# Attention outputs as values times transposed weights, four heads in four column quarters

**Trace summary.** The page is one execution under the profiler, slowest core; times in us unless marked ns, Lnnn a source line. Parts: engine busy times, 40 slices in busy tenths (PEclk is TensorE's granted clock), DMA queues, the critical chain, the costliest instruction groups (busy, mean ns, idle before and its releaser), DMA issues. The chain is left out here.

```text
span 2493.9 us, 39286 instructions
## 1 busy us (share of the span) xinstructions
PE 2177.1 (87%) x12450; PEld 1558.0 (62%) x12451; DVE 1246.9 (50%) x2853; ACT 684.6 (27%) x1600; POOL 843.4 (34%) x840
## 2 busy tenths in 40 slices
PE   1888988885999999499999999999999846788786
PEld 1666666662556555388888888888888722333332
DVE  5787787753223222246666666666666601121212
ACT  2222222212222222244443333443434101111110
POOL 4455555531333333213333344333332211212111
PEclk9999999997999999569999999999999868899898
DMA  7222222213222232411111111122110079999994
GB/s 264 77 85 84 84 84 84 67 43 114 93 94 94 91 95 71 130 52 52 52 52 53 52 53 52 58 75 74 52 52 18 18 262 352 357 351 363 351 356 111
DMA packets 132104, 306.91 MB, mean 123 GB/s; under 512 B 37554, under 2 KB 45746, under 8 KB 123764
## 3 DMA queue, kind: packets, MB, share of 16 engines
q1 hardware_dynamic: 105076, 252.29, 29.2%
q0 software_dynamic: 26880, 52.68, 7.6%
HBM read 244.75 MB, written 62.33 MB: 123 GB/s over the span
## 5 line engine op out<-in xcount | busy, mean ns | idle before, releaser
L1501 POOL DMA_INDIRECT list<-attn_pair,attn_pos x192 | 201.8, 1051 | 385.5 <-DVE attn_pos L1618 331.9
L947 PE MATMUL routed_gu_ps<-first_ffn_wgu,routed_xT 128*128 x576 | 262.6, 599 | 0.0
L1410 ACT ACTIVATE attn_pr<-attn_score_ps,attn_nmax 128x128 f32<-128x128 f32 (+1 forms) x512 | 172.9, 420 | 218.1 <-DVE attn_nmax L1538 218.1
L309 PE MATMUL attn_ffn_ps<-attn_xnT_high,attn_wgu_high 128*128 128x256 f32 x704 | 208.9, 297 | 2.6 <-DVE attn_hT_low L1630 2.6
L1301 PEld LDWEIGHTS attn_out_ps<-attn_v,attn_prT 128*128 128x128 f32 x1536 | 192.9, 202 | 19.8 <-issue 12.4
L1301 PE MATMUL attn_out_ps<-attn_v,attn_prT 128*128 128x33 f32 x1536 | 197.9, 282 | 5.0 <-DVE attn_prT L1543 4.3
L309 PE MATMUL attn_ffn_ps<-attn_xnT_low,attn_wgu_high 128*128 128x256 f32 x704 | 200.1, 284 | 0.0
L309 PE MATMUL attn_ffn_ps<-attn_xnT_high,attn_wgu_low 128*128 128x256 f32 x704 | 199.9, 284 | 0.0
L1868 PE MATMUL routed_y_ps<-routed_wdn_a,routed_hT 128*64 128x512 f32 (+1 forms) x192 | 113.2, 737 | 82.6 <-DVE routed_hT L1941 82.6
L947 PEld LDWEIGHTS routed_gu_ps<-first_ffn_wgu,routed_xT 128*128 128x128 f32 x576 | 105.4, 193 | 105.4 <-issue 105.4
L1538 DVE TENSOR_REDUCE attn_nmax<-attn_score_ps 128x2 f32<-128x256 f32 (+1 forms) x256 | 130.7, 552 | 80.5 <-PE attn_score_ps L1274 80.0
(11 more groups left out here) (255 smaller groups left out, 4948.5 us busy)
## 6 DMA issues: line engine op xcount, KB each, us to landing
routed_wgu_a<-in_w_gu SPq DMA_DIRECT2D x32, 1408.0 KB, 12.6
routed_wgu_b<-in_w_gu SPq DMA_DIRECT2D x32, 1408.0 KB, 15.9
wkv_x<-in_x SPq DMA_DIRECT2D x32, 512.0 KB, 3.9
attn_y<-y SPq DMA_DIRECT2D x32, 512.0 KB, 6.0
routed_wdn_a<-in_w_down SPq DMA_DIRECT2D x32, 512.0 KB, 7.3
routed_wdn_b<-in_w_down SPq DMA_DIRECT2D x32, 512.0 KB, 9.3
wkv_vT<-in_ctxT SPq DMA_DIRECT2D x16, 512.0 KB, 4.2
xn<-wkv_xn SPq DMA_DIRECT2D x16, 512.0 KB, 3.4
```

The lines of the kernel that those rows point to most:

```text
L309: ins = nc.tensor.matmul(out, a[i], b[j], start=start and n == 0, stop=stop and n == 2)
L947: ins = nc.tensor.matmul(gu_ps[t.s % 2][:], xT[t.s % 2][:, k, :], wgu[:, bass.ds(e, 1), k, :].rearrange("p a n -> p (a n)"), start=(k == 0 ...
L1410: nc.scalar.activation(pr[u % 2][:, a, j:2 * j + 1, :].rearrange("p k t -> p (k t)"), score_ps[:, a, j * P:(2 * j + 1) * P], ACT.Exp, bias ...
L1501: nc.gpsimd.indirect_dma_start(io["list1"], bass.IndirectOffsetOnAxis(ap=pos[b.s][:, j, k:k + 1], axis=0), pair[b.s][:, j, k, :], None, bo ...
```

**Old kernel.**

| | us |
|---|---|
| median of 3 runs (lowest, highest) | 2500.52 (2496.55, 2511.55) |
| the profiled execution: its own time, its span | 2495.66, 2493.9 |
| TensorE matmul busy, of the span | 2177.1 (87%) |
| VectorE busy | 1246.9 (50%) |
| GpSimd busy | 843.4 (34%) |
| ScalarE busy | 684.6 (27%) |

**Task.**

```python
x = x + jnp.tanh(g_xattn[0]) * _L0_xattn_ref(16, 256, 512, w, u, _layernorm(x), ctx_2048)   # a scan
x = x + jnp.tanh(g_ffn[0]) * _L0_ffn_ref(_layernorm(x), ...)      # 8 experts, top 2, and a shared one
x = x + jnp.tanh(g_xattn[1]) * _L1_xattn_ref(_layernorm(x), ctx_2048, ctx_2048)
x = x + jnp.tanh(g_ffn[1]) * _L1_ffn_ref(_layernorm(x), ...)      # 64 experts, top 6, and a shared one

# _L1_xattn_ref(query, key, value); the 256 tokens are one chunk, so this is
scores = jnp.einsum('bhqd,bhkd->bhqk', q, k) * SCALE              # 16 heads of 32
scores = jnp.where(causal, -jnp.inf, scores)
p = jnp.exp(scores - scores.max(-1, keepdims=True))
out = jnp.einsum('bhqk,bhkd->bhqd', p / p.sum(-1, keepdims=True), v)
```

**Modification.** The value products change sides: 32 value channels of a head are the weights and its turned exponentials stream, so that the result has channels on partitions; four heads go to four quarters of the array's columns. The sums are made in the same way, with a block of 32 columns of ones as the weights. ScalarE copies both results to SBUF, TensorE turns them back in four transposes, and VectorE divides as before. All this happens once for four heads. The turned keys now come from the host by a DMA, the ones beside the values and GpSimd's copy go, the turned exponentials have four buffers for two, and GpSimd's stores of a batch's lists come one turn later, two a unit.

```diff
-USES = UNITS + 2
+USES = UNITS + 1
+GROUPS = HEADS // 4
...
-        v1 = [m.sb(f"v1_{s}", [P, TJ, HEADS, D + 1]) for s in range(2)]
...
-        prT = [m.sb(f"prT_{n}", [P, 2, 3, P]) for n in range(2)]
-        rden = m.sb("rden", [P, 4 * TJ])
+        prT = [m.sb(f"prT_{n}", [P, 2, 3, P]) for n in range(4)]
+        outT = [m.sb(f"outT_{n}", [P, 2 * T]) for n in range(2)]
+        ones = m.sb("ones", [P, D])
+        rden = m.sb("rden", [P, TJ, HEADS])
...
             @block.sync
...
+                    sp.dma_start(kT[b.s][:].rearrange("p k t -> p (k t)"),
+                                 io["ctxT"][bass.ds(b.i, 1)].rearrange("a p n -> (a p) n")).then_inc(k_in[b.s], 16)
...
             @block.tensor
...
-                def pre(b, n):
-                    if n == 0:
-                        pe.wait_ge(norm1.done_s, 2 * b.i + 2)
-                        to_channels(q_tok, use_pre(b, 0))
-                    else:
-                        pe.wait_ge(ctx_in[b.s], 16 * (b.round + 1))
-                        to_channels(ctx[b.s], use_pre(b, 1))
+                def pre(b):
+                    pe.wait_ge(norm1.done_s, 2 * b.i + 2)
+                    to_channels(q_tok, use_pre(b))
...
-                def values(b, u):
+                def values(b, g):
                     for bank in range(2):
-                        pe.wait_ge(tr_ev[bank], use(b, u) + 1)
...
-                    for a in range(2):
-                        h = 2 * u + a
-                        for j in range(TJ):
-                            at0 = ((h % 4) * TJ + j) * (D + 1)
-                            for k in range(j + 1):
-                                ins = nc.tensor.matmul(out_ps[:, at0:at0 + D + 1], prT[u % 2][:, a, j + k, :],
-                                                       v1[b.s][:, k, h, :], start=(k == 0), stop=(k == j))
-                    if u % 2:
-                        ins.then_inc(pv_s, 1)
+                        pe.wait_ge(tr_ev[bank], use(b, 2 * g + 1) + 1)
...
+                    wait(pe, out_ev, GROUPS * b.i + g)
+                    for at0 in (0, T):
+                        for k in range(TJ):
+                            for n in range(4):
+                                h = 4 * g + n
+                                v = ctx[b.s][:, k, h * D:(h + 1) * D] if at0 == 0 else ones[:]
+                                ins = nc.tensor.matmul(out_ps[n * D:(n + 1) * D, at0 + k * P:at0 + T], v,
+                                                       prT[h // 2 % 4][:, h % 2, 2 * k:k + 2, :].rearrange("p k t -> p (k t)"),
+                                                       start=(k == 0), stop=(k == TJ - 1), tile_position=(0, n * D))
+                    ins.then_inc(pv_s, 1)
+
+                def back(b, g):
+
+                    pe.wait_ge(outT_s, GROUPS * b.i + g + 1)
+                    for j in range(2 * TJ):
+                        ins = nc.tensor.transpose(out_ps[:, j * P:(j + 1) * P], outT[g % 2][:, j * P:(j + 1) * P], c.ident[:])
+                    ins.then_inc(back_s, 1)
...
-                def down(b, j):
+                def down(b, j, between=None):
                     pe.wait_ge(freed, FB1 * b.i + TJ + M1 + j + 1 + (j == 0))
                     for k in range(M1):
+                        if k == 2 and between:
+                            back(between, GROUPS - 1)
...
                             scores(b.after(), 0)
-                        if PRE_AT <= u < PRE_AT + 2 and not b.last:
-                            pre(b.after(), u - PRE_AT)
+                        if u and u % 2 == 0:
+                            back(b, u // 2 - 1)
+                        if u == PRE_AT and not b.last:
+                            pre(b.after())
...
-                        values(b, u)
+                        if u % 2:
+                            values(b, u // 2)
...
-                    if not b.first:
-                        down(b.before(), 0)
+                    if b.first:
+                        back(b, GROUPS - 1)
+                    else:
+                        down(b.before(), 0, b)
...
             @block.scalar
...
+                def out_copy(b, g):
+                    act.wait_ge(pv_s, GROUPS * b.i + g + 1)
+                    nc.scalar.copy(outT[g % 2][:], out_ps[:]).then_inc(outT_s, 1)
...
             @block.gpsimd
...
                 def turn(b):
-                    if not b.first:
-                        norm2.pool(nc, pool, b.before())
-                    if not b.last:
-                        merge(b.after())
-                        norm1.pool(nc, pool, b.after())
-                        values(b.after())
-                    if not b.first:
-                        scatter(b.before())
+                    for u in range(UNITS):
+                        if u == 0 and not b.first:
+                            norm2.pool(nc, pool, b.before())
+                        if u in (1, 2) and not b.last:
+                            merge(b.after(), (u - 1,))
+                        if u == PRE_AT - 1 and not b.last:
+                            norm1.pool(nc, pool, b.after())
+                        if b.third:
+                            scatter(b.before().before(), u)
...
             @block.vector
...
                 def outputs(b, g):
 
-                    dve.wait_ge(pv_s, UNITS // 2 * b.i + g + 1)
-                    o = out_ps[:, 0:4 * TJ * (D + 1)].rearrange("p (h j d) -> p j h d", j=TJ, d=D + 1)
-                    r = rden[:].rearrange("p (j h) -> p j h", j=TJ)
-                    v.reciprocal(r, o[:, :, :, D]).then_inc(out_c, 1)
-                    dve.wait_ge(out_c, UNITS // 2 * b.i + g + 1)
-                    v.tensor_tensor(at[:, :, 4 * g:4 * g + 4, :], o[:, :, :, 0:D],
-                                    r.unsqueeze(3).to_broadcast([P, TJ, 4, D]), ALU.mult).then_inc(out_ev, 1)
+                    dve.wait_ge(back_s, GROUPS * b.i + g + 1)
+                    o, sums = (out_ps[:, at0:at0 + T].rearrange("p (j h d) -> p j h d", j=TJ, d=D) for at0 in (0, T))
+                    v.reciprocal(rden[:, :, 4 * g:4 * g + 4], sums[:, :, :, 0]).then_inc(out_c, 1)
+                    dve.wait_ge(out_c, GROUPS * b.i + g + 1)
+                    v.tensor_tensor(at[:, :, 4 * g:4 * g + 4, :], o,
+                                    rden[:, :, 4 * g:4 * g + 4].unsqueeze(3).to_broadcast([P, TJ, 4, D]), ALU.mult).then_inc(out_ev, 1)
```

More of the change, by code:

```diff
@@ L1132, in attention_phase @@
         ctx_in = [m.sem(f"ctx_in{s}") for s in range(2)]
+        k_in = [m.sem(f"k_in{s}") for s in range(2)]
         staged = [m.sem(f"weights_staged{n}") for n in range(2)]
@@ L1135, in attention_phase @@
         weights_in, init_s, ones_s = m.sem("weights_in"), m.sem("bases_made"), m.sem("ones_made")
-        vals_s, score_s, max_s, exp_s = m.sem("values_made"), m.sem("scores"), m.sem("maxima"), m.sem("exps")
+        score_s, max_s, exp_s = m.sem("scores"), m.sem("maxima"), m.sem("exps")
         tr_s = [m.sem("bank0_transposed"), m.sem("bank1_transposed")]
         tr_ev = [m.sem("bank0_read"), m.sem("bank1_read")]
-        pv_s, out_c, out_ev = m.sem("outputs"), m.sem("out_steps"), m.sem("outputs_read")
+        pv_s, outT_s, back_s = m.sem("outputs"), m.sem("outputs_copied"), m.sem("outputs_back")
+        out_c, out_ev = m.sem("out_steps"), m.sem("outputs_read")
         xn_tr, xn_high = m.sem("xn_transposed"), m.sem("xn_high")
@@ L1151, in use, with use_pre @@
             def use(b, u):
-                return USES * b.i + 2 + u + (0 if b.last else (u > PRE_AT) + (u > PRE_AT + 1))
-            def use_pre(b, n):
-                return n if b.first else use(b.before(), PRE_AT + n) + 1
+                return USES * b.i + 1 + u + (0 if b.last else (u > PRE_AT))
+            def use_pre(b):
+                return 0 if b.first else use(b.before(), PRE_AT) + 1
             WHOLE, PARTS = S1 // P * P, KC + M1
@@ L1188, in load @@
                     if not b.first:
-                        wait(sp, vals_s, b.i - 1)
+                        wait(sp, score_s, UNITS * (b.i - 1))
                         alone(sp)
-                        wait(sp, tr_s[0], use_pre(b.before(), 1))
-                        alone(sp)
-                        wait(sp, tr_s[1], use_pre(b.before(), 1))
+                    sp.dma_start(kT[b.s][:].rearrange("p k t -> p (k t)"),
+                                 io["ctxT"][bass.ds(b.i, 1)].rearrange("a p n -> (a p) n")).then_inc(k_in[b.s], 16)
+                    if not b.first:
+                        wait(sp, pv_s, GROUPS * (b.i - 1))
                         alone(sp)
@@ L1264, in scores @@
                         for j in range(TJ):
-                            pe.wait_ge(tr_ev[j], use_pre(b, 1) + 1)
+                            pe.wait_ge(tr_ev[j], use_pre(b) + 1)
+                        pe.wait_ge(k_in[b.s], 16 * (b.round + 1))
                     wait(pe, exp_s, 4 * (UNITS * b.i + u))
@@ L1287, in transpose @@
```

(103 more changed lines are left out.)

**Forecast.** The prediction took TensorE to bound the attention stage: 11.0 us a batch removed against 8.1 to 8.9 added, 34 to 46 us less over sixteen batches. Likeliest was 2463 us, range 2440 to 2492 us.

**After the run.** The edit cost 0.96% of the run time.

| | before | after |
|---|---|---|
| median (lowest to highest) of 10 runs each on the same chip | 2501.8 us (2491.3 to 2511.6) | 2524.5 us (2515.5 to 2532.0) |
| ratio, 95% interval | | 1.0096 (1.0072 to 1.0120) |
| span of the profiled execution | 2493.9 us | 2518.4 us |
| attention: first to last start of its addition to x | 861.4 us (1092.0 to 1953.4) | 903.2 us (1084.0 to 1987.2) |

The last line is read from VectorE's addition of the attention output to x (L1558 before, L1572 after), which starts once a batch: sixteen starts, fifteen turns. The turns take 41.8 us more. What comes before the first start takes 8.0 us less, what comes after the last takes 9.3 us less (540.5 to 531.2), and together that is the 24.5 us between the two spans.

What follows compares the result with a forecast made beforehand.

Steps and rivals of the forecast that it cites:

- The sum of the work: TensorE in the attention stage: 11.0 us a batch removed, 8.1 to 8.9 added, so 2.1 to 2.9 us less a batch.
- my 2.0 to 2.3 us together: TensorE's new products and transposes back for a group of four heads, with 0.3 to 0.5 us for shapes and weight loads.
- the other engines have idle time ... so what counts is TensorE's own time: Attention stage: TensorE is busy for all 100 us from 1500 to 1600 us, so its own time sets the pace.
- I count nothing for either: ScalarE's copy of the result and the transposes back lengthen the chain to the second norm; both were put at no cost.
- The strongest case against me: Attention products: four quarters don't overlap, 5.1 us a group, about 2680 us; slower by over 1% was given 0.08.
- 0.3 to 0.5 us a group for shapes and weight loads: TensorE's new products: estimate for changing between the array's shapes and for weight loads that a 128-column step doesn't hide.

**Why the prediction was wrong.**

I forecast 2463 us, faster by 34 to 46 us of TensorE work; measured were 2524.5 us beside 2501.8 us.

**The sum of the work was right in the main.** Removed were value products of 2.5 us for four heads and eight key transposes of 0.91 us a batch; added were 1.44 us of products and 0.49 us of transposes for four heads, 1.93 us against my 2.0 to 2.3 us together. These pieces make 3.3 us a batch. Over the stretch from the first to the last batch's addition to x, fifteen turns of one batch each, TensorE's busy time fell by 2.8 us a turn once both disturbances named below were taken out, near the upper end of my 2.1 to 2.9 us.

**The step that failed** is "the other engines have idle time ... so what counts is TensorE's own time", and with it "I count nothing for either". I looked at the share of busy time, and at the one place where GpSimd's stores went away (ahead of the second norm). I didn't ask where the stores went. They went between the two additions of routed results that the next batch's first norm waits for. Before, that norm started 4.94 us after the first addition, and VectorE, which frees a bank of TensorE's results behind the norm, did so 0.97 us before TensorE needed it; with two stores of 1.0 us each and their issue between the additions the norm starts after 7.36 us, and TensorE waits.

**The main cause of the loss** is that order on GpSimd: it makes TensorE wait 1.9 to 3.0 us in thirteen of the fifteen turns, 29.4 us in all, and run below its full clock after some of these waits. With only the additions put next to each other the kernel takes 2479.6 us instead of 2524.5 us (0.9928 of before instead of 1.0096), the fifteen turns fall from 903.2 to 864.3 us, and 3.2 us of this wait are left. The same order put alone into the old kernel makes TensorE wait 17.2 us and the kernel 22 us longer. The gain on TensorE makes it worse: the remaining 12.2 us of the 29.4 come only together with the new products, which fits TensorE arriving earlier at this bank.

**The second cause** is one that no row I had read could show: the head of TensorE's attention loop moved in its code, from 240 instructions ahead of the end of a block of 256 to 29 ahead. After each of the five jumps back TensorE now stands still, 13.0 us in all, and the granted clock drops behind it. With TensorE's turns written out, so that nothing jumps, the kernel takes 2507.7 us, 12 to 17 us less (by the ratios to the kernel before, or by the medians); with 45 instructions of padding ahead of the loop instead (and the additions together) it takes 16 us less than without them. The old kernel with its head moved to the same place gets the gap at the same five jumps, and its fifteen turns take 19.1 us more. The traces show the loads of code: TensorE stands still until 2.2 to 2.9 us after a second load of 16 KiB has started, and where 240 instructions are left in the first block it doesn't stop.

**What is left.** With both taken out the changed kernel takes 2459.7 us beside 2497.8 us, 38 us less. That this lies inside the 34 to 46 us that I had forecast is in part luck: the fifteen turns are only 21.1 us shorter, since new small waits eat half of the 42 us of work that they save, and 10.3 us ahead of them and 9.5 us behind them make up the rest. One more batch's 2.8 us explains little of that, and what else shortened these two ends wasn't tried; the new order on GpSimd alone, in the old kernel, didn't shorten them. The new waits are those for the exponentials in a turn's last transposes (0.5 us a turn), for the bank of the transposed norm (0.25 us a turn), for the bank that VectorE frees behind the first norm (7.2 us in all), and 4.3 us once in the first turn. Whether ScalarE's new copy or the longer chain to the second norm makes them wasn't tried.

The strongest case against me was four quarters that don't overlap, at 5.1 us a group and about 2680 us. Its "11 us more" a batch left out the 0.3 to 0.5 us a group for shapes and weight loads that the forecast itself had; with them it is 12 to 13 us. The quarters do overlap; the loss came from work that the diff only rearranges.

**What to carry to other kernels.**

When one engine is busy all the time, every other engine's order still matters: for each operation that a change moves on another engine, find the wait that now ends behind it, and compare the delay with the slack there (here 0.97 us, against 2.4 us). A gain on the bounding engine uses up the same slack from the other side. If a loop is jumped back to, any edit of the code ahead of it moves its head, so look at the first operations of a round for a wait that nothing explains before putting a difference down to the edit itself; and compare against the same code with padding ahead of the loop, whose own cost (20 us for 211 instructions here) has to be taken off.

**What the runs showed of the hardware.**

- Four column quarters overlap in f32 as two halves do: 32 instructions with 1536 columns a quarter, counting both instructions of each product, took 1.44 us; at the rate of the halves (0.83 ns a column) it is 1.28 us. What is over, 0.16 us a group, has to cover weight loads and the change of the array's shape.
- A jump back cost TensorE 1.6 to 2.6 us, and once 4.0 us, when its target stood at place 227 of a block of 256 instructions, and nothing or 0.27 us at place 16. The Trainium skill ("Runtime: NRT & Kernel Launch", Instruction fetch mechanics) has the blocks and the stall, and the trace's loads of 16 KiB agree with it as to the blocks; but here the place of the target decided whether there was a stall. The loads fit one reading, which is mine: the rest of the target's block is worked through while the next one is loaded, and that takes 2.2 to 2.9 us from the start of the load. VectorE's loop cost it 2.8 to 3.1 us at each jump in every kernel; its head wasn't moved, and the loads that fall beside its gaps are of 8 KiB.
- A gap of 2.15 us was followed by some 6 us at a granted clock near the lower level, with 512-column products every 0.43 us instead of 0.23 us. In the changed kernel the turns with a jump took 6.6 us more than the others, for gaps of 2.6 us a turn; in the old kernel with its head moved they took 3.5 us more, for 1.8 us. Not every such gap lowered the clock: in that kernel one of 2.13 us was followed by a full clock, and that turn took 60.0 us instead of 57.7.
